# Flamingo-style block on eight cores: top-lag masking moves to GpSimd, and the second heads' weights go ahead of an aggregate

## The chip, the cores and the metric

The kernel runs on the 8 cores of one Trainium2 chip, one batch element per core; the cores do not talk to each other. The metric is the device time of the slowest core in microseconds. TensorE is PE below, VectorE is DVE, ScalarE is ACT, GpSimd is POOL, and SyncE (SP) issues all DMAs from one queue, in order.

## The reference

```python
# per batch element: x, ctx [256, 1024]; 8 heads of 128
def autocorrelation(Q, K, V):
    corr = ifft(fft(q) * conj(fft(k))).real          # over the 256 positions
    w, idx = top_k(corr, 11)                         # 11 largest lags of each channel
    w = softmax(w)
    out = sum(w_i * v[min(idx_i + pos, 255)] for i in range(11))
x = x + tanh(g_xattn) * autocorrelation(layernorm(x), ctx, ctx)
h = quantised(rmsnorm(layernorm(x)) * rms_weight)    # 8 bit, scale per token
gate, up = h @ quantised(Wg).T, h @ quantised(Wu).T  # weights: 8 bit, scale per row
out = quantised(silu(gate) * up) @ quantised(Wd).T
x = x + tanh(g_ffn) * out
```

## The kernel before, in words

The kernel has two jobs that run beside each other. One is the attention part: Fourier transforms as matmuls with constant tables, all in float32. The other is the quantising of the weights of the feed-forward part: 22 units of gate and up rows (128 rows of each, 1 MB) and 8 units of down rows (1.4 MB). Each unit is loaded by DMA, DVE takes the largest magnitude of each row (`largest_rows`, L841) and a reciprocal (L864), POOL rounds to bytes (L571, two instructions a unit), PE transposes (L1208), ACT widens to bf16 (L660). Each engine's program is a list written by hand, in which `weights(n)` means "bring this engine's share of the weight units up to unit n". The order of these calls against the attention steps is the schedule, and semaphores join the engines.

The attention part treats the eight heads as two groups of four, h = 0 and h = 1, called the first and the second heads below. For each group: spectra of keys, held values and queries; products (L894, L909, L911 on DVE); correlations (L1257 on PE); `correlations(h)` and `largest(h)` on DVE, which find the 11 largest of 256 lags with two rounds of `max` (8 values) and `match_replace`, and overwrite all 11 in a copy R with the number TAKEN; `exponents(h)` on ACT (W = exp(corr - max), L735). `keep(h)` on DVE (L951) zeroes every exponential whose lag was not taken and sums the rest in the same instruction, and a reciprocal of the sums follows (L956). ACT scales W by it (`normalise_weights`, L740), PE transposes W (L1266), ACT empties these, PE makes the spectra of the weights (`weight_spectra`, L1273). With them DVE makes `weighted(h)` (L966), POOL `key_products(h)` (L598) and `held_products(h)` (L605), and PE the two aggregates of the group, `aggregate(h, 0)` (L1282, L1285, eight matmuls) and `aggregate(h, 1)` (L1289, L1290, five matmuls). `residual(h, t)` on DVE (L975, L979) adds an aggregate to x.

PE's results go to four PSUM banks in turn in the order of the list `WORK`. After the second heads' residuals come the second layer norm (L1028), its inverse root on POOL (L630), the token scales (L1042 to L1054), and the rounding of the tokens on ACT (L780), with which the gate and up matmuls (L1346) can begin.

Gate and up units are loaded into 8 rooms: four of their own and four extra ones, which lie over attention tiles and are free only once those were read. `GU_ROOMS` says which unit goes to which room, `WD_ROOMS` the same for the down units; a load waits for the rounding of the unit that was in the room (or, for an extra room, for the attention step that reads last what lies there).

Of the kernel before, what the change touches and what calls it, by code (L numbers as in the profile page):

```python
# [31 lines left out]
TAKEN = -3.0e38  # L32
# [11 lines left out]
FIRST_EXTRA = 11  # L44
# [3 lines left out]
GU_ROOMS = [0, 1, 2, 3, 0, 1, 2, 3, 0, 1, 2, 4, 5, 6, 7, 3, 0, 1, 2, 4, 5, 6]  # L48
WD_ROOMS = ["U", 0, 2, "q2", 1, "U", 0, 2]
# [80 lines left out]
RMS_LOAD = 9  # L130
# [11 lines left out]
def _two(*names):  # L142
# [7 lines left out]
        + [("corr", 1, 1), ("corr", 1, 0)] + [("agg", 0, 0), ("agg", 0, 1)] + _two(("wt", 1),)  # L150
        + [("wf", 1, i) for i in range(4)] + [("agg", 1, 0), ("agg", 1, 1)]
# [38 lines left out]
def program(nc, io, out):  # L190
    ctx = ExitStack()
    with ctx:
# [24 lines left out]
        M1 = sb("M1", [P, HEADS, 8])  # L217
        M2 = sb("M2", [P, HEADS, 8])
# [32 lines left out]
        KS0, US0, S1_0 = (quarters(part(2 * D)) for _ in range(3))  # L251
        KS, US = [KS0, KS1], [US0, US1]
        kf = halves(part(D))
# [84 lines left out]
        mask_done = sem("mask_done")  # L338
# [141 lines left out]
        def _(sp):  # L480
            def load(u):
                if u == NI:

                    sp.wait_ge(tokens_rounded, NT)
                elif u == FIRST_EXTRA:

                    full(sp, "agg", 0, 1)
                    sp.wait_ge(u_swapped[1], 64)
# [47 lines left out]
            for u in range(5, RMS_LOAD):  # L536
# [5 lines left out]
            sp.wait_ge(mask_done, 2 * HEADS)  # L542
# [15 lines left out]
        def _(pool):  # L558
# [61 lines left out]
            full(pool, "agg", 0, 1)  # L620
            pool.wait_ge(u_swapped[1], 64)
            for words in floors(region[:, EXTRA_AT:EXTRA_AT + EXTRA * GU_ROOM]):
                pool.memset(words, FLOOR).then_inc(floors_set, 1)
            weights(9)
            key_products(1)
            held_products(1)
            weights(READY)
# [25 lines left out]
        def _(act):  # L653
# [82 lines left out]

            def normalise_weights(h):
                act.wait_ge(inverse_sum_done, h + 1)
                for n in range(HEADS):
                    act.activation(W[:, n, :], W[:, n, :], ACT.Copy, scale=rz[:, n:n + 1]).then_inc(weights_done, 1)  # L740

            def weight_spectra(h, step):
                if step == 0:
# [3 lines left out]
                    for i in range(2):  # L747
                        empty(WT[:, i, :], "wt", h, i)
# [11 lines left out]
            exponents(0)  # L760
            weights(2)
# [7 lines left out]
            exponents(1)  # L769
            weights(5)  # L770
# [51 lines left out]
        def _(dve):  # L822
# [7 lines left out]
            def largest_rows(u):  # L830

                if u == FIRST_EXTRA:
                    dve.wait_ge(floors_set, 4)
# [92 lines left out]
            def largest(h):  # L926

                if h == 1:
                    dve.wait_ge(mask_done, HEADS)
# [11 lines left out]

                link(dve.memset(M2[:, :, TOPK - 8:8], TAKEN), pad_done, h + 1)
                for n in range(HEADS):
                    dve.match_replace(R[:, n, :], M2[:, n, :], R[:, n, :], TAKEN).then_inc(taken16_done, 1)

            def keep(h):

                for n in range(HEADS):
                    dve.wait_ge(taken16_done, HEADS * h + n + 1)
                    dve.wait_ge(exp_done, HEADS * h + n + 1)  # L950
                    dve.scalar_tensor_tensor(out=W[:, n, :], in0=R[:, n, :], scalar=-1.0e38, in1=W[:, n, :],  # L951
                                             op0=ALU.is_lt, op1=ALU.mult, accum_out=Z[:, n:n + 1]).then_inc(mask_done, 1)
                dve.wait_ge(mask_done, HEADS * (h + 1))
                if h == 1:
                    dve.wait_ge(weights_done, HEADS)
                dve.reciprocal(rz[:, :], Z[:, :]).then_inc(inverse_sum_done, 1)  # L956
# [51 lines left out]
            keep(0)  # L1008
# [170 lines left out]
        def _(pe):  # L1179
# [81 lines left out]
            def weight_transposes(h):  # L1261
                pe.wait_ge(weights_done, HEADS * (h + 1))
                for half in range(2):
                    bank = use("wt", h, half)
                    for n in range(HEADS):
                        mm = pe.transpose(bank[:, n * P:(n + 1) * P], W[:, n, half * P:(half + 1) * P], ident[:, :])  # L1266
                    filled(mm, "wt", h, half)
# [191 lines left out]
```

## Time and profile before

| | us |
|---|---|
| median of 3 runs | 188.16 (188.07 to 188.91) |
| profiled execution, its own time | 188.64 |
| its span, slowest core (core 1) | 186.6 |
| spans of the other cores | 183.9 to 186.2 |
| busy in the span: DVE, PE, POOL, ACT | 154.9, 151.6, 115.5, 110.4 |

The span runs from the first to the last instruction of a core; the execution's own time has some 2 us more around it. A row of the timeline gives the start and the length of a run of equal instructions, and in square brackets the idle time of the engine before it with the instruction that ended it. Down to the token scales, near 94.5 us, the attention part and the first 12 weight units are worked on; from there to about 146 us the gate and up matmuls with the remaining units; then the down matmuls.

### The profile page before, as it was taken

To read this page: it belongs to the slowest core of one execution; us is meant where nothing else is said; L and a number is where in the kernel's file an instruction comes from. 1 tells how busy PE (TensorE), PEld (TensorE's weight loads), DVE (VectorE), ACT (ScalarE), POOL (GpSimd) and SP (SyncE) were. 2 spreads that over 40 slices of the span, in tenths; PEclk is the share of its full clock that TensorE was granted. 3 is DMA by queue.
4 is the path that set the end of the run, shared out by engine and by line. 5 is a ranking of instruction groups with operands and counts; after the bars stand their busy time and mean duration, and the time that the engine had idled before them with its cause. 6 is when DMAs were issued, how large, how long until landed. Compare 5 with 4: busy or idle time off the path is not lost.

```text
span 186.6 us, 2931 instructions; the slowest of 8 cores (183.9 to 186.6 us)
## 1 busy us (share of the span) xinstructions
PE 151.6 (81%) x1061; PEld 106.4 (57%) x1061; DVE 154.9 (83%) x244; ACT 110.4 (59%) x143; POOL 115.5 (62%) x109
## 2 busy tenths in 40 slices
PE   0395699479999985996049999999999876999994
PEld 0132465055844532442037998998777754789893
DVE  0268999999999499988699879999998789999353
ACT  2036246674515479203059799999479698737660
POOL 1010896019997029999919979999977705058800
PEclk9997898857988999988855999999999999999999
DMA  5899999592970499999996960887999800000132
GB/s 144 239 328 294 377 337 242 155 302 86 316 218 2 120 289 297 316 337 341 351 364 220 382 220 0 281 327 224 338 312 303 337 0 4 0 4 28 32 112 58
DMA packets 8781, 40.29 MB, mean 216 GB/s; under 512 B 1346, under 2 KB 3522, under 8 KB 5056
## 3 DMA queue, kind: packets, MB, share of 16 engines
q1 hardware_dynamic: 8768, 40.11, 66.0%
q8 instruction: 8, 0.13, 0.3%
q14 instruction: 5, 0.04, 0.1%
HBM read 37.49 MB, written 1.05 MB: 207 GB/s over the span
## 4 chain that ended last, share of the span: by engine, by line
PE 39%; DVE 36%; POOL 8%; issue 7%; ACT 5%; DMA 3%; DVEq 0%; POOLq 0%
DVE am L841 16%; PE work L1390 11%; PE work L1346 7%; POOL stage L571 5%; PE work L1226 3%; DMA region<-in_ctx 3%; PE work L1273 3%; DVE region L1067 3%; PE work L1282 2%; PE slots L1208 2%; PE work L1285 2%; PE work L1289 2%; PE work L1257 2%; DVE region L1138 2%; DVE region L1094 2%
## 5 line engine op out<-in xcount | busy, mean ns | idle before, releaser
L660 ACT ACTIVATE wT<-slots 128x2048 bf16<-128x2048 int8 (+1 forms) x22 | 40.1, 1863 | 15.0 <-PE slots L1208 15.0
L841 DVE TENSOR_REDUCE am<-raw 128x2 f32<-128x2050 f32 (+1 forms) x19 | 46.2, 2431 | 1.0 <-DVE region L894 0.2
L571 POOL TENSOR_SCALAR stage<-raw,rw 128x1024 int8<-128x1024 f32 x30 | 34.0, 1151 | 20.4 <-DVE rw L864 20.3
L1346 PE MATMUL work<-region,wT 128*128 128x256 bf16 (+1 forms) x352 | 42.1, 278 | 1.1 <-ACT region L801 1.1
L1346 PEld LDWEIGHTS work<-region,wT 128*128 128x128 bf16 (+1 forms) x352 | 34.8, 100 | 6.7 <-ACT region L801 1.9
L1226 PE MATMUL work<-region,const 128*128 128x512 f32 x28 | 18.2, 806 | 9.8 <-DVE region L885 9.8
L1390 PE MATMUL work<-region 128*128 128x128 bf16 x352 | 24.0, 220 | 1.3 <-ACT region L814 1.3
L841 DVE TENSOR_REDUCE am<-region 128x2 f32<-128x2050 f32 (+2 forms) x10 | 23.9, 2390 | 0.1
L1390 PEld LDWEIGHTS work<-region 128*128 128x128 bf16 x352 | 20.6, 98 | 4.7 <-ACT region L814 2.3
L709 ACT ACTIVATE region<-work 128x512 f32<-128x512 f32 x18 | 10.5, 595 | 19.0 <-PE work L1226 13.6
L1208 PE MATMUL slots<-ident,stage 128*128 128x128 f32 x86 | 14.8, 296 | 4.3 <-POOL stage L571 4.3
L671 ACT ACTIVATE region<-slots 128x2048 bf16<-128x2048 int8 x8 | 15.0, 1870 | 5.5 <-PE slots L1214 5.5
L575 POOL TENSOR_SCALAR stage<-raw,rw 128x2560 int8<-128x2560 f32 x5 | 12.0, 2396 | 9.9 <-DVE rw L867 9.9
L571 POOL TENSOR_SCALAR stage<-region,rw 128x1024 int8<-128x1024 f32 x13 | 15.3, 1189 | 4.3 <-DVE rw L864 4.1
L1208 PEld LDWEIGHTS slots<-ident,stage 128*128 128x128 f32 x86 | 11.0, 152 | 10.4 <-issue 3.7
L1226 PEld LDWEIGHTS work<-region,const 128*128 128x128 f32 x28 | 6.6, 252 | 18.0 <-DMA const<-in_fwd 7.7
L642 POOL TENSOR_TENSOR region<-region 128x256 f32<-128x256 f32 x20 | 14.6, 739 | 2.8 <-ACT region L801 2.6
L797 ACT ACTIVATE region<-region,am 128x256 f32<-128x256 f32 (+1 forms) x22 | 11.9, 542 | 6.6 <-DVE region L1067 5.1
L575 POOL TENSOR_SCALAR stage<-region,rw 128x2560 int8<-128x2560 f32 x3 | 7.2, 2399 | 6.3 <-DVE rw L867 6.2
L801 ACT ACTIVATE region<-work,am 128x256 f32<-128x256 f32 x20 | 10.7, 534 | 0.0
L1147 DVE SCALAR_TENSOR_TENSOR region<-work,cols,const 128x128 f32<-128x128 f32 x16 | 5.0, 346 | 5.5 <-ACT const L709 3.6
L598 POOL TENSOR_TENSOR region<-region 128x1024 f32<-128x1024 f32 x4 | 9.4, 2364 | 0.0
(122 smaller groups left out, 244.8 us busy)
## 6 DMA issues: line engine op xcount, KB each, us to landing
raw<-in_wgu SPq DMA_DIRECT2D x15, 1024.0 KB, 9.6
raw<-in_wd SPq DMA_DIRECT2D x5, 1376.0 KB, 10.2
region<-in_wgu SPq DMA_DIRECT2D x6, 1024.0 KB, 13.9
region<-in_wd SPq DMA_DIRECT2D x3, 1376.0 KB, 9.5
region<-in_ctx SPq DMA_DIRECT2D x2, 512.0 KB, 8.0
xl<-in_x SPq DMA_DIRECT2D x2, 512.0 KB, 8.4
region<-region SPq DMA_DIRECT2D x4, 256.0 KB, 4.4
out<-xl SPq DMA_DIRECT2D x7, 128.0 KB, 1.8
```

The costliest lines, as they stand in the source:

```text
L571: pool.tensor_scalar(to[:, g * D:(g + 1) * D], raw_gu(u)[:, g, :], rw[:, u, g:g + 1], QMAX, ALU.mult, ALU.mult).then_inc(rounded_by_pool, 1)
L575: pool.tensor_scalar(to[:, 0:WD_PACKED], src[:, 0:WD_PACKED], rw[:, u, 0:1], 1.0, ALU.mult, ALU.mult).then_inc(rounded_by_pool, 1)
L642: pool.tensor_tensor(hidden_tile(i), hidden_tile(i), gs[p % 2][:, i % 2, :], ALU.mult).then_inc(hidden_done, 1)
L660: act.activation(wT[:, u % WT_SLOTS].rearrange("p g (b e) n -> p (g b) e n", e=QUAD)[:, 0:blocks], slot_bytes(at, 0, blocks), ACT.Copy).th ...
L671: act.activation(quads[:, 0:4], slot_bytes(at, 0, 4), ACT.Copy).then_inc(slot_free, 1)
L797: act.activation(t, t, ACT.Silu, scale=am[0:n, i, 0:1]).then_inc(silu_done, 1)
L801: act.activation(hidden_tile(i), work[:, b, L:2 * L], ACT.Copy, scale=am[:, i, 1:2]).then_inc(freed("gu", i), 1)
L841: dve.tensor_reduce(am[:, u, 0:n], src, AX_X, ALU.max, apply_absolute_value=True).then_inc(row_max_done, 1)
L1208: mm = pe.transpose(dst[:, b, :], words[:, b * P:(b + 1) * P], ident[:, :])
L1226: filled(pe.matmul(use(name, h, i), table(first, i), src[:, i, :], start=True, stop=True), name, h, i)
L1346: mm = pe.matmul(bank[0:n, g * L:(g + 1) * L], w, qT[:, k, :], start=(k == 0), stop=(k == NK - 1))
L1390: mm = pe.matmul(work[:, b, t * P:(t + 1) * P], q2[0:n, i, t * P:(t + 1) * P], wdT[j % WDT_SLOTS][0:n, i, :], start=(i == 0), stop=(i == N ...
```

## The change

The masking. DVE no longer masks. POOL multiplies the exponentials by R itself: where a lag was taken, R holds TAKEN, now a power of two (-2^120), and elsewhere a correlation, which is nothing beside it. The emptying of the transposed weights on ACT divides by TAKEN. The sum of the 11 exponentials is made by itself: the 11 largest values, less the maximum, are written by DVE to a new tile `tops`, ACT takes their exponential in an instruction of its own, DVE adds them up and takes the reciprocal, between its second and third replacement. ACT scales each head's W once POOL has multiplied it; PE transposes head by head, both halves of one head and then the next, so both banks fill at the end.

The order. PE now makes the second heads' weight transposes and spectra ahead of `aggregate(0, 1)`. DVE brings three weight units (to 10) ahead of `weighted(1)` instead of two, and `residual(0, 1)` behind it. POOL has `keep(0)` and `keep(1)` in its list, and rounds unit 6 only behind `keep(1)`.

The rooms. Of the extra rooms two are free after `aggregate(0, 0)` and two after `aggregate(0, 1)`; before, all four after `aggregate(0, 1)`. The rooms are given out anew, from unit 10 on, and the load of the RMS weights goes from in front of unit 9 to in front of unit 12.

```diff
-TAKEN = -3.0e38
+TAKEN = -2.0 ** 120
-FIRST_EXTRA = 11
-GU_ROOMS = [0, 1, 2, 3, 0, 1, 2, 3, 0, 1, 2, 4, 5, 6, 7, 3, 0, 1, 2, 4, 5, 6]
-WD_ROOMS = ["U", 0, 2, "q2", 1, "U", 0, 2]
+GU_ROOMS = [0, 1, 2, 3, 0, 1, 2, 3, 0, 1, 4, 5, 2, 3, 0, 6, 7, 1, 4, 5, 2, 3]
+WD_ROOMS = ["U", 0, "q2", 1, 2, "U", 0, 1]
+FIRST_EXTRA, THIRD_EXTRA = GU_ROOMS.index(GU_SLOTS), GU_ROOMS.index(GU_SLOTS + 2)
-RMS_LOAD = 9
+RMS_LOAD = 12
...
-        + [("corr", 1, 1), ("corr", 1, 0)] + [("agg", 0, 0), ("agg", 0, 1)] + _two(("wt", 1),)
-        + [("wf", 1, i) for i in range(4)] + [("agg", 1, 0), ("agg", 1, 1)]
+        + [("corr", 1, 1), ("corr", 1, 0)] + [("agg", 0, 0)] + _two(("wt", 1),)
+        + [("wf", 1, i) for i in range(4)] + [("agg", 0, 1), ("agg", 1, 0), ("agg", 1, 1)]
...
@@ POOL
+            def keep(h):
+                for n in range(HEADS):
+                    pool.wait_ge(exp_done, HEADS * h + n + 1)
+                    pool.wait_ge(taken16_done, HEADS * h + n + 1)
+                    pool.tensor_tensor(W[:, n, :], W[:, n, :], R[:, n, :], ALU.mult).then_inc(kept_done, 1)
...
             fold_second()
+            weights(3)
+            keep(0)
             weights(5)
             key_products(0)
             held_products(0)
+            weights(6)
+            keep(1)
             weights(7)
@@ ACT
+            def top_exponents(h):
+                act.wait_ge(shifted_done, h + 1)
+                act.activation(tops[:, :, :], tops[:, :, :], ACT.Exp).then_inc(top_exps_done, 1)
...
                 for n in range(HEADS):
+                    act.wait_ge(kept_done, HEADS * h + n + 1)
                     act.activation(W[:, n, :], W[:, n, :], ACT.Copy, scale=rz[:, n:n + 1]).then_inc(weights_done, 1)
...
-                        empty(WT[:, i, :], "wt", h, i)
+                        act.activation(WT[:, i, :], full(act, "wt", h, i), ACT.Copy,
+                                       scale=1.0 / TAKEN).then_inc(freed("wt", h, i), 1)
@@ DVE
+                dve.tensor_tensor(tops[:, :, :], M[:, :, 0:TOPK], M[:, :, 0:1].broadcast_to([P, HEADS, TOPK]),
+                                  ALU.subtract).then_inc(shifted_done, 1)
                 link(dve.memset(M2[:, :, TOPK - 8:8], TAKEN), pad_done, h + 1)
                 for n in range(HEADS):
                     dve.match_replace(R[:, n, :], M2[:, n, :], R[:, n, :], TAKEN).then_inc(taken16_done, 1)
-
-            def keep(h):
...
-                    dve.scalar_tensor_tensor(out=W[:, n, :], in0=R[:, n, :], scalar=-1.0e38, in1=W[:, n, :],
-                                             op0=ALU.is_lt, op1=ALU.mult, accum_out=Z[:, n:n + 1]).then_inc(mask_done, 1)
...
-                dve.reciprocal(rz[:, :], Z[:, :]).then_inc(inverse_sum_done, 1)
+                    if n == 1:
+                        dve.wait_ge(top_exps_done, h + 1)
+                        link(dve.tensor_reduce(Z[:, :], tops[:, :, :], AX_X, ALU.add), sum_done, h + 1)
+                        dve.reciprocal(rz[:, :], Z[:, :]).then_inc(inverse_sum_done, 1)
...
             largest(0)
-            keep(0)
...
             largest(1)
-            keep(1)
             residual(0, 0)
+            weights(10)
+            weighted(1)
             residual(0, 1)
-            weights(9)
-            weighted(1)
@@ PE
             aggregate(0, 0)
             weights(6)
-            aggregate(0, 1)
             weight_transposes(1)
             weights(7)
             weight_spectra(1)
+            aggregate(0, 1)
             weights(9)
```

On PE, behind the transposes of unit 5, the program before has the second aggregate of the first heads (L1289 and L1290) in front of the second heads' weight transposes (L1266) and spectra (L1273):

```order
14 L1208 MATMUL slots<-ident,stage 128x128 x4
15 L1289 MATMUL work<-region,const 128x512 x4
16 L1290 MATMUL work<-region,const 128x512
17 L1266 MATMUL work<-ident,region 128x128 x8
18 L1208 MATMUL slots<-ident,stage 128x128 x4
19 L1273 MATMUL work<-region,const 128x512 x4
20 L1208 MATMUL slots<-ident,stage 128x128 x8
21 L1282 MATMUL work<-region,const 128x512 x4
```

In the changed program the same lines are numbered 1232 (units), 1293 (weight transposes), 1301 (spectra), 1317 and 1318 (the second aggregate) and 1310 (the third):

```order
14 L1232 MATMUL slots<-ident,stage 128x128 x4
15 L1293 MATMUL work<-ident,region 128x128 x8
16 L1232 MATMUL slots<-ident,stage 128x128 x4
17 L1301 MATMUL work<-region,const 128x512 x4
18 L1317 MATMUL work<-region,const 128x512 x4
19 L1318 MATMUL work<-region,const 128x512
20 L1232 MATMUL slots<-ident,stage 128x128 x8
21 L1310 MATMUL work<-region,const 128x512 x4
```

The five matmuls of the second aggregate moved from in front of the transposes to behind the spectra; nothing was added or removed.

On POOL, from the second heads' fold on, the program before has the roundings of units 1 to 4 (L571), the key and held products, and the roundings of units 5 and 6:

```order
16 L571 TENSOR_SCALAR stage<-raw,rw 128x1024 x8
17 L598 TENSOR_TENSOR region<-region 128x1024 x2
18 L605 TENSOR_TENSOR region<-region 128x1024 x2
19 L571 TENSOR_SCALAR stage<-raw,rw 128x1024 x4
20 L623 MEMSET region 128x4 x2
```

In the changed program the roundings are L581, the products L615 and L622, and the new multiplies L608:

```order
16 L581 TENSOR_SCALAR stage<-raw,rw 128x1024 x4
17 L608 TENSOR_TENSOR region<-region 128x256 x4
18 L581 TENSOR_SCALAR stage<-raw,rw 128x1024 x4
19 L615 TENSOR_TENSOR region<-region 128x1024 x2
20 L622 TENSOR_TENSOR region<-region 128x1024 x2
21 L581 TENSOR_SCALAR stage<-raw,rw 128x1024 x2
22 L608 TENSOR_TENSOR region<-region 128x256 x4
23 L581 TENSOR_SCALAR stage<-raw,rw 128x1024 x2
24 L644 MEMSET region 128x2 x2
```

Four multiplies stand behind unit 2 and four between units 5 and 6.

## Rows read from the trace of the kernel before

**Rows 1.** Busy time by stage, core 1: PE, PEld, DVE, ACT, POOL; granted clock; DMA.

```profile
62.50:95.00 32.50, 21.64 (x63) 9.95 (x61) 26.64 (x38) 12.07 (x11) 23.95 (x19) 0.90 0.97 313
95.00:137.00 42.00, 40.46 (x340) 35.55 (x341) 39.39 (x38) 36.48 (x46) 36.74 (x38) 0.92 0.74 258
```

**Rows 2.** Timeline of DVE, first heads: start, length, engine, line.

```profile
34.32 0.41 DVE L951 SCALAR_TENSOR_TENSOR region<-region 128x256 f32<-128x256 f32 x1
...
36.02 1.23 DVE L909 TENSOR_TENSOR region<-work,region 128x1024 f32<-128x1024 f32 x1
```

**Rows 3.** Timeline of DVE, second heads.

```profile
58.58 1.15 DVE L951 SCALAR_TENSOR_TENSOR region<-region 128x256 f32<-128x256 f32 x1
...
60.91 0.75 DVE L975 SCALAR_TENSOR_TENSOR xl<-work,tanhs,xl 128x512 f32<-128x512 f32 x1
...
64.72 0.75 DVE L975 SCALAR_TENSOR_TENSOR xl<-work,tanhs,xl 128x512 f32<-128x512 f32 x1 [2.22 <-PE work L1290]
...
66.23 2.27 DVE L841 TENSOR_REDUCE am<-raw 128x2 f32<-128x2050 f32 x1
```

**Rows 4.** Timeline of PE, from the second aggregate to the last.

```profile
59.69 4.06 PE L1289 MATMUL work<-region,const 128*128 128x512 f32 x8
...
64.44 1.04 PE L1266 MATMUL work<-ident,region 128*128 128x128 f32 x8
...
65.79 3.70 PE L1273 MATMUL work<-region,const 128*128 128x512 f32 x8
...
73.79 3.60 PE L1282 MATMUL work<-region,const 128*128 128x512 f32 x8
...
80.96 4.38 PE L1289 MATMUL work<-region,const 128*128 128x512 f32 x8
```

**Rows 5.** Timeline of DVE, core 1: the last two residuals and the variances.

```profile
81.28 0.75 DVE L975 SCALAR_TENSOR_TENSOR xl<-work,tanhs,xl 128x512 f32<-128x512 f32 x1 [0.38 <-PE work L1285]
...
86.49 0.75 DVE L975 SCALAR_TENSOR_TENSOR xl<-work,tanhs,xl 128x512 f32<-128x512 f32 x1 [0.34 <-PE work L1290]
...
91.93 0.16 DVE L1042 TENSOR_TENSOR cols<-cols 128x2 f32<-128x2 f32 x1 [1.70 <-POOL cols L630]
```

**Rows 6.** The same on core 2: last residual and variances.

```profile
86.38 0.75 DVE L975 SCALAR_TENSOR_TENSOR xl<-work,tanhs,xl 128x512 f32<-128x512 f32 x1 [0.75 <-PE work L1290]
...
90.33 0.16 DVE L1042 TENSOR_TENSOR cols<-cols 128x2 f32<-128x2 f32 x1 [0.61 <-POOL cols L630]
```

**Rows 7.** Timeline of POOL: roundings, key products, roundings, inverse root.

```profile
55.07 4.40 POOL L571 TENSOR_SCALAR stage<-raw,rw 128x1024 int8<-128x1024 f32 x4
...
73.43 4.68 POOL L598 TENSOR_TENSOR region<-region 128x1024 f32<-128x1024 f32 x2
...
82.71 5.36 POOL L571 TENSOR_SCALAR stage<-raw,rw 128x1024 int8<-128x1024 f32 x4
...
91.19 0.71 POOL L630 TENSOR_TENSOR cols<-cols,minus_half 128x2 f32<-128x2 f32 x1
```

**Rows 8.** POOL's products of 128x256: ns least, median, most; first and last start.

```profile
L642 POOL TENSOR_TENSOR region<-region x20: 727/741/747, 106.6 to 144.7; 128x256 f32<-128x256 f32 x20
```

**Rows 9.** PE in three stretches, core 4, then 5: busy, clock, DMA share, GB/s.

```profile
65.34:69.50 4.16, 4.16 (x10) 0.81 1.02 237
...
72.24:77.00 4.76, 4.76 (x9) 0.72 0.99 306
77.00:80.40 3.40, 3.40 (x9) 1.00 1.00 313
```

**Rows 10.** A tiny DVE instruction.

```profile
92.12 0.16 DVE L1043 TENSOR_TENSOR cols<-cols 128x2 f32<-128x2 f32 x1
```

**Rows 11.** Loads: count, KB each, us from issue to landing.

```profile
raw<-in_wgu SPq DMA_DIRECT2D x15, 1024.0 KB, 9.6
```

**Rows 12.** Down units 1 and 2: SP's issues, and DVE's reading of unit 2.

```profile
115.42 2.51 SPq L498 DMA_DIRECT2D raw<-in_wd  x2
...
133.29 3.01 DVE L841 TENSOR_REDUCE am<-raw 128x1 f32<-128x2752 f32 x1
```

More of the change, by code:

```diff
@@ L216, in program @@
         cols = sb("cols", [P, 64])
-        M1 = sb("M1", [P, HEADS, 8])
-        M2 = sb("M2", [P, HEADS, 8])
+        M = sb("M", [P, HEADS, 16])
+        M1, M2 = M[:, :, 0:8], M[:, :, 8:16]
+        tops = sb("tops", [P, HEADS, TOPK])
         nmax = sb("nmax", [P, HEADS])
@@ L250, in program @@
         ck = part(2 * D).rearrange("p (h t c) -> p h t c", h=2, t=NT)
-        KS0, US0, S1_0 = (quarters(part(2 * D)) for _ in range(3))
+        KS0 = quarters(part(2 * D))
+        kf = halves(part(D))
+        US0, S1_0 = (quarters(part(2 * D)) for _ in range(2))
         KS, US = [KS0, KS1], [US0, US1]
-        kf = halves(part(D))
         qf_room = part(D)
@@ L337, in program @@
         exp_done = sem("exp_done")
-        mask_done = sem("mask_done")
+        shifted_done = sem("shifted_done")
+        top_exps_done = sem("top_exps_done")
+        sum_done = sem("sum_done")
+        kept_done = sem("kept_done")
         inverse_sum_done = sem("inverse_sum_done")
@@ L485, in load @@
                 elif u == FIRST_EXTRA:
+                    full(sp, "agg", 0, 0)
+                    sp.wait_ge(u_swapped[1], 64)
+                elif u == THIRD_EXTRA:
                     full(sp, "agg", 0, 1)
-                    sp.wait_ge(u_swapped[1], 64)
                 elif rounded_over(u):
@@ L535, in _ @@
             swap_held(0)
-            for u in range(5, RMS_LOAD):
+            for u in range(5, 9):
                 load(u)
@@ L540, in _ @@
                 sp.dma_start(gates[:, n:n + 1], io[name].partition_broadcast(P)).then_inc(gate_in, 16)
-            sp.wait_ge(mask_done, 2 * HEADS)
+            for u in range(9, RMS_LOAD):
+                load(u)
+            sp.wait_ge(kept_done, 2 * HEADS)
             sp.dma_start(w_rms, io["w_rms"].partition_broadcast(P)).then_inc(rms_in, 16)
@@ L618, in _ @@
             held_products(0)
+            weights(6)
+            keep(1)
             weights(7)
-            full(pool, "agg", 0, 1)
+            full(pool, "agg", 0, 0)
             pool.wait_ge(u_swapped[1], 64)
-            for words in floors(region[:, EXTRA_AT:EXTRA_AT + EXTRA * GU_ROOM]):
+            for words in floors(region[:, EXTRA_AT:EXTRA_AT + 2 * GU_ROOM]):
                 pool.memset(words, FLOOR).then_inc(floors_set, 1)
@@ L626, in _ @@
             held_products(1)
+            full(pool, "agg", 0, 1)
+            for words in floors(region[:, EXTRA_AT + 2 * GU_ROOM:EXTRA_AT + 4 * GU_ROOM]):
+                pool.memset(words, FLOOR).then_inc(floors_set, 1)
             weights(READY)
@@ L760, in _ @@
             exponents(0)
+            top_exponents(0)
             weights(2)
@@ L769, in _ @@
             exponents(1)
+            top_exponents(1)
             weights(5)
@@ L830, in largest_rows @@
             def largest_rows(u):
-                if u == FIRST_EXTRA:
-                    dve.wait_ge(floors_set, 4)
+                if u in (FIRST_EXTRA, THIRD_EXTRA):
+                    dve.wait_ge(floors_set, 4 if u == FIRST_EXTRA else 6)
                 if u < NI:
@@ L928, in largest @@
                 if h == 1:
-                    dve.wait_ge(mask_done, HEADS)
+                    dve.wait_ge(kept_done, HEADS)
                 for n in range(HEADS):
@@ L1261, in weight_transposes @@
             def weight_transposes(h):
-                pe.wait_ge(weights_done, HEADS * (h + 1))
                 for half in range(2):
[L1264 to L1267, printed above, removed]
+                    use("wt", h, half)
+                for n in range(HEADS):
+                    pe.wait_ge(weights_done, HEADS * h + n + 1)
+                    for half in range(2):
+                        b, _ = work_use("wt", h, half)
+                        mm = pe.transpose(work[:, b, n * P:(n + 1) * P], W[:, n, half * P:(half + 1) * P], ident[:, :])
+                        if n == HEADS - 1:
+                            filled(mm, "wt", h, half)
             def weight_spectra(h):
```

6 lines of the change are left out of this document (removed).

## The prediction, made before the changed kernel ran

> **What bounds the kernel now.** I read the stages first [rows 1]. From 95 to 137 us VectorE (DVE) is busy 39.4 of 42 us. From 62.5 to 95 us nobody is full: DVE has 26.6 of 32.5 us, GpSimd (POOL) 24.0, TensorE (PE) 21.6. This is the end of the attention part, so a chain through several engines sets its length, and from 95 us on every engine's work hangs on the token scales that close it. I expect a gain there to reach the end of the kernel whole, and read the chain in time order.
>
> DVE picks the 11 largest lags of the first four heads, masks with four two-input instructions, and goes on at 36.02 [rows 2]. For the second four the mask starts at 58.58 and DVE goes on at 60.91; the first of the four took 1.15 us where the usual is 0.41 [rows 2, 3]. Then DVE waits 2.22 us for PE, which does the first heads' second aggregate from 59.69 to 64.44, and only then the second heads' weight transposes and, from 65.79, their spectra [rows 3, 4]. PE then has little to do up to 73.79, because the products that the next aggregates read come after the spectra. DVE's last residual, behind the last aggregate, stands at 86.49 and its first step on the variances at 91.93, after 1.70 us of waiting for POOL, whose rounding of weights ran to 91.2 [rows 4, 5, 7].
>
> **The change, part by part.** Times are core 1's, the slowest core: span 186.6 us, own time 188.64, so 2.04 lies around the span, and that execution is 0.48 above the median of 188.16.
>
> *First heads.* Removed from DVE: 36.02 less 34.32 is 1.70. Added: a subtraction of 128x44, a reduction of it to 128x4, and the reciprocal moved between the replacements. A tiny instruction is 0.16 [rows 10], so three are at least 0.5; at the 0.41 of a 128x256 instruction they are 1.2. I take 0.7 for their size nearer to the tiny one: DVE is 1.0 ahead (0.5 to 1.2). The multiplies go to POOL, which is idle there until DVE has the next weight unit; four at 0.74 [rows 8] start with the first replacement and end near 36.5. PE's transposes wait for DVE's next products anyway. That both halves of the transposed weights now fill together costs PE up to 0.75, hidden by the four weight units that DVE reduces meanwhile; without that cover, 0.75.
>
> *Second heads.* Removed from DVE: 60.91 less 58.58, 2.33. Added 0.7, and perhaps a wait. The 1.15 of the first masking instruction against 0.41 was beside a POOL rounding that ended at 59.5 [rows 3, 7]; the new subtraction also reads two SBUF tensors, and stands beside the rounding of one unit. So it pays 0 to 0.75; I take 0.4. The Trainium skill, "GPSIMD Engine Reference", section "8. Key points", says that GpSimd shares its SBUF interfaces with VectorE and contends with instructions there that have two SBUF inputs or run in a 2-port mode. That rule speaks against the change: by it alone the subtraction would pay the whole 0.75, by the usual row nothing, and the sum would move by 0.35 either way; the long row agrees with it.
> DVE is then 1.0 + 2.33 − 0.7 − 0.4 = 2.2 ahead.
>
> *The weights' way to PE.* The first of the last four replacements (0.4 each, in front of 58.58) ended at 57.4; 1.0 earlier by the first heads and 0.6 later by the subtraction it ends at 57.0. POOL multiplies at 0.74 and is the slower of the two: done at 60.0 (57.0 + 2.96). ScalarE scales the last head by 60.5, PE transposes it by 60.8. What holds PE next is the weight unit that now stands behind the multiplies on POOL: two instructions of 1.10 [rows 7], 62.2, and PE's last transposes of it end at 62.7. The spectra start at 62.7 instead of 65.79: 3.1 ahead.
>
> *PE from there.* Spectra 3.70 (four matmuls), the moved aggregate 4.75 (five), two units of transposes 0.9 (1.35 for the twelve between 64.44 and 65.79, so 0.45 for four), the third aggregate 7.17 (eight), the last 5.45 (five) [rows 4]. In all 22 matmuls of 512 columns in 21.07 us, 0.96 each, and 0.9: the last ends at 84.7. So of the 3.1 us only 1.7 is left at the last residual (84.8 for 86.49), since the moved aggregate (4.75) replaces a nearly idle stretch of 4.3 that still needs 0.9.
> Do its inputs come in time? DVE: the first residual starts behind the first aggregate (59.69 less 0.45 for a unit's transposes, and some 0.3 earlier: 58.9) and ends 1.55 later; three units at 2.4 (the first of 66.23 took 2.27, and a reciprocal), 67.7, weighted products 70.1, needed at 72.1. POOL: units to 67.5, key and held products 9.3 (73.43 to 82.71), 76.8; needed one by one from 75.6 and 79.4. Both hold by 2 us or more [rows 3, 7]. DVE then has slack of 1 to 2 us, so the third weight unit moved ahead of the products costs nothing; with no slack it would cost its 2.4.
>
> *Behind the last residual.* POOL's last roundings end at 83.5 to 85.3 (three units at 2.2, as from 55.07, to 2.8, as from 82.71) [rows 7], before the variances at 86.7. Core 1 needs 5.44 from the residual to the step on the variances, 1.70 of it waiting; core 2, where POOL was free sooner, 3.95 [rows 5, 6]. The 1.5 between them is gained: POOL's lead over PE pays it.
>
> *Loads.* The norm's weights no longer stand ahead of units 9 to 11 in the DMA queue, and the first extra rooms open behind the first aggregate (59) and not the second (64.4), so loads come earlier; a load takes about 10 us to land [rows 11], and each of units 9 to 12 is needed 6 us or more after its issue into an idle queue. Late in the kernel the second down unit waits for the rounding of one unit more: it went at 117.6 and will go some 3.6 us later, about 121 on the old scale; DVE wants it at 133.29 [rows 12], over 12 us later, so at nothing; if it landed late, 1 to 2 us.
>
> *Sum.* 1.7 + 1.5 = 3.2 on core 1. The time is that of the slowest of eight cores. On core 5, after waits, PE's four matmuls took 4.76 us at a granted clock of 0.72, where four at 1.00 took 3.40 [rows 9]. The changed kernel has one such wait, before 62.7, and with eight cores one of the later ones is likely to pay part of the 1.36: I subtract 0.4. So 2.8: 185.8 for this execution, **185.4** for the median.
>
> **Rivals.**
> *PE at its slower pace (chance 0.16).* Core 4's four spectra took 4.16 at 0.81, 1.04 each [rows 9]. 22 at that are 22.9, 1.8 more than in the sum. Left is 1.4: 186.8. For it: long 512-column stretches show 0.81 in several rows; against: no core shows it throughout.
> *PE at full pace (0.12).* 22 at 0.85 are 18.7, 2.4 less; but DVE needs 5.2 from the third residual to the last (81.28 to 86.49) [rows 5] and is ready at 77.5, so no earlier than 82.7: gain 3.8 + 1.5 = 5.3, 182.9; with part of it 183.5.
> *No change (0.17).* The multiplies are slow or held up by DVE (each of eight at twice 0.74 puts 3 us into the way to PE), or the moved rooms make a later unit late by 2 us; either eats the 2.8: 187.5 to 188.5. Against: 20 such multiplies lay within 0.727 to 0.747 beside DVE work [rows 8].
> *Slower (0.07).* The wait before 62.7 drops PE to its lower level of 1.2 GHz for the stretch behind it. Each matmul there costs 0.85 more; it decides from the fourth (3.2 / 0.85), and all nine of spectra and moved aggregate would cost 7.7, 192.6. For it is core 5's 4.76; against, that there only part of four matmuls was slow. The Trainium skill, "TensorE: Matmul & The Clock Gate", section "HAM oscillation — how this bites in real kernels", tells of exactly such waits between bursts that start each burst cold; core 5's row agrees for its first matmuls.
>
> **How the numbers follow.** The forecast has 0.48, its own range 184.4 to 186.5. The range for 8 in 10 reaches over the full and slow pace and into no change: 183.4 to 187.6; outside are the slower case and edges of the others. A change of under 0.5% (0.9 us, so 187.2 to 189.1) is about what a measurement of this kernel can't tell from none. Faster by more: 0.48 + 0.12 + 0.16 = 0.76; within: 0.17; slower: 0.07.
>
> **What would show it.** No masking instruction on DVE, and DVE's last replacement of the second heads near 58.5. POOL's four multiplies at 0.74 from 57. PE's second spectra near 62.7, then nine matmuls in one run, the third aggregate at 72, the last ending near 84.7. No wait of 1.70 for POOL's power. From the token scales to the end the same distance as before. Wrong if PE's clock is under 0.77 from 62 to 85 us (21.1 + 3.2 us for 22 matmuls of 0.85), if the multiplies take over a microsecond, or if DVE waits for loads after 95 us.

## The result, and the profile after

The changed kernel took 186.01 us (median of 4, 185.54 to 186.72), the kernel before in the same comparison 188.53 (4 runs). The ratio is 0.988 (95% interval 0.985 to 0.992): faster by 2.2 us, 2.5 by the medians; forecast were 185.4 and 2.8. (In some executions the cores of one die or of both run at a lower granted clock and end some per cent later; ratios, means and readings of single cores here go by the others.) In the profiled execution the spans of the eight cores are 180.4 to 184.2 us where they were 183.9 to 186.6; their mean went from 185.11 to 182.09, 3.0 us. The slowest core gained 2.4, less than the mean, and why is the main thing to see here.

The stages on the slowest core, now core 4 (columns as in [rows 1]):

```profile
62.50:95.00 32.50, 24.92 (x62) 11.57 (x61) 26.06 (x37) 12.60 (x10) 23.30 (x20) 0.81 0.99 318
95.00:137.00 42.00, 41.27 (x354) 36.22 (x353) 39.31 (x37) 36.78 (x49) 38.79 (x39) 0.94 0.72 235
```

From 62.5 to 95 us PE went from 21.6 to 24.9 us busy, at a granted clock of 0.81 and not 0.90. DVE, second heads and behind:

```profile
55.86 0.20 DVE L974 TENSOR_TENSOR tops<-M 128x44 f32<-128x44 f32 x1
...
56.92 0.19 DVE L981 TENSOR_REDUCE Z<-tops 128x4 f32<-128x44 f32 x1
57.14 0.18 DVE L982 RECIPROCAL rz<-Z 128x4 f32<-128x4 f32 x1
...
58.23 0.75 DVE L1001 SCALAR_TENSOR_TENSOR xl<-work,tanhs,xl 128x512 f32<-128x512 f32 x1
...
71.77 0.75 DVE L1001 SCALAR_TENSOR_TENSOR xl<-work,tanhs,xl 128x512 f32<-128x512 f32 x1 [1.91 <-PE work L1318]
...
80.26 0.75 DVE L1001 SCALAR_TENSOR_TENSOR xl<-work,tanhs,xl 128x512 f32<-128x512 f32 x1 [2.13 <-PE work L1313]
...
85.48 0.75 DVE L1001 SCALAR_TENSOR_TENSOR xl<-work,tanhs,xl 128x512 f32<-128x512 f32 x1 [0.27 <-PE work L1318]
...
89.30 0.16 DVE L1066 TENSOR_TENSOR cols<-cols 128x2 f32<-128x2 f32 x1 [0.60 <-POOL cols L654]
```

The masks are gone and the three new instructions take 0.57 together [rows 2, 3]. DVE waits for PE at each of the last three residuals; from the last residual to the variances it needs 3.82 us, where core 1 needed 5.44 and core 2 3.95 [rows 5, 6]. PE on the same core:

```profile
58.73 1.16 PE L1293 MATMUL work<-ident,region 128*128 128x128 f32 x6 [1.29 <-ACT region L769]
60.14 0.44 PE L1293 MATMUL work<-ident,region 128*128 128x128 f32 x2 [0.25 <-ACT region L769]
60.79 0.41 PE L1232 MATMUL slots<-ident,stage 128*128 128x128 f32 x2 [0.21 <-POOL stage L581]
61.79 0.44 PE L1232 MATMUL slots<-ident,stage 128*128 128x128 f32 x2 [0.59 <-POOL stage L581]
62.07 5.29 PE L1301 MATMUL work<-region,const 128*128 128x512 f32 x8
67.20 3.60 PE L1317 MATMUL work<-region,const 128*128 128x512 f32 x8
...
72.36 3.60 PE L1310 MATMUL work<-region,const 128*128 128x512 f32 x8
75.80 4.32 PE L1313 MATMUL work<-region,const 128*128 128x512 f32 x8
79.95 4.38 PE L1317 MATMUL work<-region,const 128*128 128x512 f32 x8
84.15 1.22 PE L1318 MATMUL work<-region,const 128*128 128x512 f32 x2
```

The order is the new one, and from 62.07 there is no gap; before, these spectra stood behind the aggregate, at 65.79 [rows 4]. But the four spectra (eight records for four matmuls) took 5.29 us; on cores 6 and 7, at a clock of 1.00, they took 3.60, and on cores 0 to 3, mostly at 0.81, 4.30 to 4.38. In front of them stand four short waits, and the clock of the spectra's first two microseconds was low:

```profile
62.00:64.00 2.00, 2.00 (x5) 0.53 1.00 328
64.00:67.00 3.00, 3.00 (x6) 0.75 1.00 284
67.00:72.00 5.00, 5.00 (x16) 1.00 1.01 316
```

(The columns: stretch, length, PE busy, granted clock, DMA.) 0.53 is nearly the lower of PE's two levels, 1.2 GHz. Core 5 entered its spectra at 0.56 as well, was at 1.00 two microseconds later, and took 4.50. The slowest core is the one that paid most. By estimate from these rows its 184.2 would be 182.5 with spectra of 3.60, inside the others' range, and 183.3 with 4.38, still the slowest: so the low level explains a good part of its lag, and not surely all. POOL's multiplies:

```profile
L608 POOL TENSOR_TENSOR region<-region x8: 726/730/742, 32.7 to 58.8; 128x256 f32<-128x256 f32 x8
```

They take what such products took before [rows 8].

### The profile page after: what moved, and what is told of

Read it like the earlier page. It is cut to its first block, busy times and chain, and to the rows that moved or that the text cites. A ratio compares the mean times of both kernels' runs of the same rounds, so it can differ in the third digit from the quotient of the medians.

```text
span 184.2 us, 2933 instructions; the slowest of 8 cores (180.4 to 184.2 us)
## 1 busy us (share of the span) xinstructions
PE 149.7 (81%) x1061; PEld 106.5 (58%) x1061; DVE 152.1 (83%) x232; ACT 111.0 (60%) x145; POOL 120.2 (65%) x119
## 4 chain that ended last, share of the span: by engine, by line
PE 40%; DVE 33%; DMA 8%; issue 6%; ACT 5%; POOL 4%; SPq 2%; DVEq 0%; POOLq 0%
DVE am L873 13%; PE work L1418 11%; PE work L1374 7%; DMA raw<-in_wgu 4%; PE work L1317 4%; DMA xl<-in_x 4%; PE work L1281 3%; PE work L1301 3%; PE slots L1232 3%; DVE region L1091 3%; POOL stage L581 2%; PE work L1313 2%; DVE region L1162 2%; PE work L1250 2%; DVE region L1118 2%
## 5 line engine op out<-in xcount | busy, mean ns | idle before, releaser
L873 DVE TENSOR_REDUCE am<-raw 128x2 f32<-128x2050 f32 (+2 forms) x20 | 47.4, 2372 | 1.6 <-DMA raw<-in_wgu 0.8
L581 POOL TENSOR_SCALAR stage<-raw,rw 128x1024 int8<-128x1024 f32 x31 | 34.3, 1120 | 13.9 <-DVE rw L896 13.3
L873 DVE TENSOR_REDUCE am<-region 128x2 f32<-128x2050 f32 (+1 forms) x9 | 22.7, 2520 | 0.1
L1250 PE MATMUL work<-region,const 128*128 128x512 f32 x28 | 14.6, 665 | 9.6 <-DMA const<-in_fwd 7.5
L733 ACT ACTIVATE region<-work 128x512 f32<-128x512 f32 x14 | 8.2, 595 | 16.9 <-PE work L1250 12.4
L1232 PE MATMUL slots<-ident,stage 128*128 128x128 f32 x86 | 14.2, 292 | 3.7 <-POOL stage L581 3.7
L1250 PEld LDWEIGHTS work<-region,const 128*128 128x128 f32 x28 | 5.6, 214 | 16.2 <-DMA const<-in_fwd 7.5
L581 POOL TENSOR_SCALAR stage<-region,rw 128x1024 int8<-128x1024 f32 x12 | 13.3, 1122 | 0.2 <-DVE rw L896 0.2
L1301 PE MATMUL work<-region,const 128*128 128x512 f32 x16 | 10.7, 830 | 0.6 <-ACT region L777 0.6
```

The lines of the kernel that those rows point to most:

```text
L581: pool.tensor_scalar(to[:, g * D:(g + 1) * D], raw_gu(u)[:, g, :], rw[:, u, g:g + 1], QMAX, ALU.mult, ALU.mult).then_inc(rounded_by_pool, 1)
L873: dve.tensor_reduce(am[:, u, 0:n], src, AX_X, ALU.max, apply_absolute_value=True).then_inc(row_max_done, 1)
L1232: mm = pe.transpose(dst[:, b, :], words[:, b * P:(b + 1) * P], ident[:, :])
L1250: filled(pe.matmul(use(name, h, i), table(first, i), src[:, i, :], start=True, stop=True), name, h, i)
L1301: filled(pe.matmul(use("wf", h, i), table(C_FWD, i % 2), WT[:, i // 2, :], start=True, stop=True), "wf", h, i)
```

## The experiments

Times were taken in three groups, each on one chip with the kernel before beside it. The time of the slowest of eight cores moves by about a microsecond from run to run, so the mean span over the cores, averaged over 3 to 16 executions of a kernel, is given too; its standard error is 0.06 to 0.12 us (e7 0.22, e8 0.16).

| kernel | mean span | less before | ratio of times (95%) |
|---|---|---|---|
| before, group 1 | 183.79 | | |
| e1 masking only | 182.47 | -1.32 | 0.994 (0.989 to 1.000) |
| e2 order and rooms only | 183.14 | -0.65 | 0.999 (0.993 to 1.004) |
| e3 unit 6 behind the spectra | 181.42 | -2.37 | 0.991 (0.988 to 0.995) |
| e4 changed kernel again | 181.84 | -1.95 | 0.992 (0.988 to 0.996) |
| before, group 2 | 183.65 | | |
| e6 PE kept busy | 180.25 | -3.40 | 0.983 (0.977 to 0.989) |
| e7 multiplies twice | 186.12 | +2.47 | 1.017 (1.008 to 1.026) |
| e8 transposes half by half | 181.57 | -2.08 | 0.993 (0.988 to 0.998) |
| before, group 3 | 183.62 | | |
| e9 PE kept busy twice | 180.75 | -2.87 | 0.988 (0.984 to 0.992) |
| e10 PE kept busy, unit 6 behind | 179.45 | -4.17 | 0.980 (0.975 to 0.984) |
| e11 RMS weights first | 182.34 | -1.28 | 1.000 (0.997 to 1.002) |
| e12 as e6 | 180.48 | -3.14 | 0.984 (0.981 to 0.988) |

Tables of means over cores below are of the profiled execution, in us: start of the second spectra, their length, start of the last residual, start of the variances.

**e1 and e2: the two halves of the change.** e1 is the changed kernel with the old order, rooms and load order:

```diff
-            weight_transposes(1)
-            weights(7)
-            weight_spectra(1)
             aggregate(0, 1)
+            weight_transposes(1)
+            weights(7)
+            weight_spectra(1)
...
             residual(0, 0)
-            weights(10)
-            weighted(1)
             residual(0, 1)
+            weights(9)
+            weighted(1)
...
```

> The changed kernel's masking (POOL multiplies, sums of the 11 largest, transposes head by head) with the order, the rooms and the place of the RMS weights as before. Theory A, the last residual and with it the time are set by PE's way through aggregates and spectra: DVE ends the second heads' replacements 2 to 2.5 us earlier but waits for the second aggregate as long as it is ahead (the wait of 2.22 us grows to 4 or more), the spectra start as before at 65 to 66, time 0 to 0.6 us below before, ratio 0.997 to 1.000. Theory B, DVE's work sets the time: 2.2 us less DVE work is 2.2 us less time, ratio 0.988.

e2 is the changed kernel with `keep(h)` back on DVE, and unit 6 on POOL without multiplies in front of it:

```diff
             largest(1)
+            keep(1)
             residual(0, 0)
...
-            weights(6)
-            keep(1)
             weights(7)
...
```

> The changed kernel with the masking back on DVE (four two-input instructions with an accumulated sum) and unit 6 rounded on POOL without multiplies in front; order of PE, DVE and the rooms as changed. Theory A: the second heads' weights are ready 2 to 2.5 us later than in the changed kernel, but PE no longer waits for unit 6's rounding, so the spectra start at 63.5 to 64.5 (changed kernel: 60.97 to 62.42 over the cores) and the time is 1 to 2.3 us above the changed kernel, ratio to before 0.993 to 1.000. Theory B, the order alone brings the gain (DVE's masking was hidden): time within 0.5 us of the changed kernel, ratio 0.988 to 0.990.

| | spectra | length | last residual | variances |
|---|---|---|---|---|
| e1 | 62.49 | 3.70 | 83.39 | 88.42 |
| e2 | 63.65 | 4.90 | 85.58 | 89.38 |
| e4 | 61.89 | 5.12 | 84.00 | 87.81 |

1.32 and 0.65 add up to the 1.95 of the whole, within the error of about 0.2. Both of my theories missed on e1: masking alone is worth neither nothing nor 2.2. e2 came out as its theory A: spectra at 63.65, 1.3 us more mean span than e4. There PE waits for the masked weights on every core, 3.3 to 3.4 us; on core 0:

```profile
61.27 1.59 PE L1293 MATMUL work<-ident,region 128*128 128x128 f32 x8 [3.41 <-ACT region L764]
```

e4 was expected at a ratio of 0.985 to 0.992 and came out at its edge, 0.992. e1 keeps POOL's late rounding (5.03 us from the last residual to the variances against 3.81 in e2 and e4: those 1.2 us come from the order), and it starts the spectra 0.6 later than e4 but runs them at full level, so that its last residual is even earlier than e4's. So the halves do touch each other, and the sum hides it.

**e5: the kernel before, with a profile.**

> The kernel before, with a profile, beside the others. With masking alone 1.3 us of the changed kernel's 1.9 us of mean core span were there, with the order alone 0.65. Theory A2: which chain is last at the second spectra depends on PE's clock. Where PE runs at 1.00 it ends the second aggregate at 61 and the weights' way over DVE's masks (about 62.3) is last, so masks moved off DVE pay even in the old order; where it runs at 0.81 the aggregate (63 to 64) is last and they do not. So in cores of this run at 1.00 from 50 to 60 us, ACT's scaling of the last head ends after PE's second aggregate; in cores near 0.81 before it. Theory B: DVE's work is last in both, then the wait for the second aggregate on DVE is under 0.5 us everywhere.

Cores 0, 1 and 4 to 7 are read (2 and 3 took 194 us). PE, then ACT's scaling, on core 0:

```profile
56.77 3.60 PE L1289 MATMUL work<-region,const 128*128 128x512 f32 x8
60.20 1.02 PE L1290 MATMUL work<-region,const 128*128 128x512 f32 x2
61.45 1.09 PE L1266 MATMUL work<-ident,region 128*128 128x128 f32 x8 [0.23 <-ACT region L740]
62.86 3.70 PE L1273 MATMUL work<-region,const 128*128 128x512 f32 x8
```

```profile
59.70 1.70 ACT L740 ACTIVATE region<-region,rz 128x256 f32<-128x256 f32 x4 [2.33 <-DVE rz L956]
```

The same five matmuls took 4.75 us in the profile I predicted from [rows 4]; here they take 4.45, the eight in front of them 7.1, and PE is done at 61.2. ACT ends at 61.4, so PE waits 0.23 us for the weights, and 0.21 to 0.24 on all six cores; all six ran at a granted clock of 1.00 from 50 to 60 us. In the first profile PE came from the aggregate at 64.44 and ACT had scaled the last head by 62.74. So what arrives last changes as A2 said. Theory B's sign stands here too, since DVE waits only 0.17 to 0.20 us for the second aggregate; against B is the first profile, where it waited 1.4 to 2.2.

But those 0.23 us are all that the second heads' masks can cost in front of the transposes, and e1 starts its spectra 0.8 us earlier than these six cores (62.49 for 63.31). Of this 0.7 is there at the first aggregate already (49.16 for 49.84): DVE reaches the products behind the first heads' masks 0.9 us earlier (34.24 for 35.15). From the first aggregate to the spectra the two kernels need nearly the same, 13.3 and 13.5 us. So the rows say that e1 gains mostly by the first heads' masks. The two profiles are of different chips, and no run moves those masks alone, so this share is read and not tested.

**e6 and e12: is the low level at the spectra caused by PE's waits?** Matmuls that nobody reads fill them:

```diff
             weights(6)
+            for columns in (512, 256):
+                pe.matmul(use("wt", 1, 0)[:, 0:columns], table(C_FWD, 0), const[:, 0:columns], start=True, stop=True)
             weight_transposes(1)
+            for _ in range(2):
+                pe.matmul(use("wf", 1, 0)[:, 0:2 * P], table(C_FWD, 0), const[:, 0:2 * P], start=True, stop=True)
             weights(7)
```

> The changed kernel with matmuls that nobody reads in PE's two waits ahead of the second heads' spectra: one of 512 and one of 256 columns in front of the weight transposes, two of 256 behind them. Theory A (PE's lower level, entered after its wait for the weights, costs 1.5 us on the mean core: four spectra matmuls in 5.1 us and not 3.6): the spectra take 3.6 to 3.9 us on nearly all cores, mean core span 1.0 to 1.5 us below the changed kernel's, ratio to before 0.982 to 0.987. Rival: the clock's fall is not tied to the wait, or the added matmuls delay the transposes: spectra as long as before or later by up to 0.5 us, ratio 0.989 to 0.994.

> The kernel of e6 again beside the others: ratio to before 0.980 to 0.986, spectra 3.6 us on nearly all cores.

In e4 four of eight cores ran the spectra in 5.8 to 6.4 us, two in 4.6 to 4.7, two in 3.60; core 3, by stretches (columns as above, with the number of instructions in round brackets and the GB/s of DMA last):

```profile
56.00:60.00 4.00, 2.01 (x10) 0.91 0.85 342
60.00:62.00 2.00, 1.66 (x6) 0.50 1.07 430
62.00:64.00 2.00, 2.00 (x4) 0.50 1.02 328
64.00:66.00 2.00, 2.00 (x3) 0.50 1.03 213
66.00:70.00 4.00, 4.00 (x10) 0.99 1.02 193
```

In e12, core 0, with 4.05 of 5 us busy ahead of the spectra:

```profile
56.00:61.00 5.00, 4.05 (x20) 1.00 0.92 298
61.00:65.00 4.00, 3.87 (x15) 1.00 1.03 332
65.00:81.00 16.00, 16.00 (x45) 1.00 0.99 279
```

All sixteen cores of e6 and e12 ran the spectra in 3.60; on the same two chips the kernels without the fillers took 4.17 (e8) and 5.00 (e11) on the mean. The start hardly moved (61.40 and 61.49 against 61.89, of which 0.3 was there at the first residual), the last residual came at 82.28 and 82.38 (e4 84.00), and against the kernel before the mean span gained 3.40 and 3.14 instead of 1.95. That is theory A of e6. So with the waits filled the low level is gone, and it costs the changed kernel 1.2 to 1.5 us of mean span. The waits do not bring it each time: cores 0 and 5 of e4 had the same four (for instance 1.74, 0.25, 0.21 and 0.59 us on core 0), stood at 1.00 and took 3.60. The Trainium skill, "TensorE: Matmul & The Clock Gate", section "HAM oscillation — how this bites in real kernels", describes bursts that start cold after waits; the 0.50 of core 3 behind its waits agrees.

**e3 and e10: unit 6 behind the spectra.**

```diff
             weight_transposes(1)
-            weights(7)
             weight_spectra(1)
+            weights(7)
             aggregate(0, 1)
```

> The changed kernel with PE's transposes of unit 6 moved from in front of the second heads' spectra to behind them. Theory A, the rounding of unit 6 behind the multiplies holds PE's spectra back: they start when ACT has emptied the transposed weights, 0.6 to 1 us earlier, and as PE is busy from there to the last residual, that residual and the end come 0.6 to 1 us earlier than in the changed kernel, ratio to before 0.982 to 0.986. Rival: the spectra start earlier but PE's clock enters them lower, or the key products on POOL become the wait: no gain, ratio as the changed kernel's, 0.987 to 0.990.

e10 is this with the matmuls of e6 as well.

> The kernel of e6 with PE's transposes of unit 6 behind the second spectra, as in e3. In e3 the spectra started 1.1 us earlier than in the changed kernel, but took 5.46 us and not 5.12, and little was gained. Theory: with PE kept at its upper level the earlier start (0.5 to 1.1 us) is kept whole, spectra 3.6 to 3.8 long, last residual 0.5 to 1.0 us earlier than in e6, ratio to e6 0.994 to 0.997. Rival: the weighted products on DVE (three weight units ahead of them) or the key products on POOL are last then and take it back: within 0.3 us of e6.

e3 started the spectra at 60.75 (1.1 us earlier), but they took 5.46; the last residual came at 83.68 (0.3 earlier), the mean span 0.4 lower. That was both sides of the expectation: the start moved as theory A said and the level took most of it, as the rival said. With the level kept (e10), spectra at 60.70 and the last residual at 81.33 on the mean of seven cores (without core 3, where DVE had its first load only at 8.94 us and not at 4.08 as on core 2, and everything behind it is late), against 61.49 and 82.38 in e12; the mean span is 1.0 below e12's. e10 is the best of all: 0.980 of the time before.

**e7: every multiply twice.**

```diff
...
+                    pool.tensor_tensor(spare[:, n, :], W[:, n, :], R[:, n, :], ALU.mult).then_inc(spare_done, 1)
                     pool.tensor_tensor(W[:, n, :], W[:, n, :], R[:, n, :], ALU.mult).then_inc(kept_done, 1)
```

> The changed kernel with every multiply of POOL made twice, the first into a tile that nobody reads: 2.8 us more on POOL for each four heads. Theory A: for the second heads it stands on the way to the spectra, which start 2.8 us later (near 64.7), PE is the last from there, and mean core span and time grow by 2.3 to 2.9 us, to the level of the kernel before or over it (ratio 0.999 to 1.008); for the first heads it is hidden. Rival: POOL's multiplies are off the path (PE bound by its clock or by the aggregates): growth under 1 us.

The second spectra start at 65.59, 3.7 us later than in e4, and the mean span is 4.4 us above the changed kernel's (+2.47 and -1.95 against the kernel before). POOL stands on the way to the spectra, as theory A said. Both numbers are over its 2.8 and 2.3 to 2.9, since its other half missed: the 2.8 us more in the first heads were not hidden. On core 1 PE waits for the last head:

```profile
36.79 1.59 PE L1298 MATMUL work<-ident,region 128*128 128x128 f32 x6 [3.81 <-DVEq L951]
39.06 0.69 PE L1298 MATMUL work<-ident,region 128*128 128x128 f32 x2 [0.68 <-ACT region L774]
40.52 6.40 PE L1306 MATMUL work<-region,const 128*128 128x512 f32 x8 [0.77 <-ACT region L782]
46.76 0.60 PE L1237 MATMUL slots<-ident,stage 128*128 128x128 f32 x4
```

Their spectra start at 40.5 and take 6.4, and the first residual comes at 58.82 and not 57.89 (means over the cores), 0.9 us later; 2.8 and 0.9 are the 3.7 at the second spectra. Why the mean span grew by 0.7 more than that stays open.

**e8: transposes half by half.**

```diff
-                for n in range(HEADS):
-                    pe.wait_ge(weights_done, HEADS * h + n + 1)
-                    for half in range(2):
+                pe.wait_ge(weights_done, HEADS * (h + 1))
+                for half in range(2):
+                    for n in range(HEADS):
...
```

> The changed kernel with the weight transposes in the old manner: after all four heads are ready, the first half of all, then the second. For the second heads the unit's transposes follow and wait for POOL anyway, so the spectra start as in the changed kernel or up to 0.3 us later; for the first heads they start up to 0.7 us earlier, under cover of DVE. Expected: within 0.4 us of the changed kernel in mean core span. Rival: overlapping transposes with the scaling is worth the 1 us that eight transposes take: 0.6 to 1 us slower.

Spectra at 61.69, -2.08 against -1.95: the same within the error, and within the 0.4 us expected. The head-by-head order is worth nothing measurable here.

**e9: the second wait kept busy too.**

```diff
             dst = slot("q", 0)
+            pe.wait_ge(mean_sq_eps_done, 1)
+            for _ in range(3):
+                pe.matmul(use("s"), table(C_FWD, 0), const[:, 0:512], start=True, stop=True)
```

> The kernel of e6 (matmuls that nobody reads in PE's waits ahead of the second spectra) with three more of 512 columns while DVE and ACT make the token scales, before the transposes of the tokens. In e6 PE was idle there for 8.2 us and then ran at 0.50: eight transposes of units in 1.91 us and not 1.04, the first gate matmuls 2.74 and not 1.91. Theory: at 1.00 the first gate pair is done 1.5 to 2.5 us earlier; DVE waited 0.8 to 0.9 and 1.29 for the first two pairs, so 0.8 to 1.6 us off the time, ratio to e6 0.991 to 0.996. Rival: DVE's reductions of units 12 to 16 are the bound there and the wait only moves: within 0.4 us of e6.

It gained nothing (-2.87 against -3.14 of e12). The transposes came at full level (1.04 for eight, core 4), but:

```profile
89.33 4.68 PE L1359 MATMUL work<-const 128*128 128x512 f32 x6 [5.11 <-DVE cols L1068]
93.84 0.60 PE L1364 MATMUL slots<-ident,region 128*128 128x128 f32 x4
94.28 0.38 PE L1324 MATMUL work<-ident,cols 128*128 128x128 f32 x2
94.49 1.04 PE L1232 MATMUL slots<-ident,stage 128*128 128x128 f32 x8
96.56 1.91 PE L1381 MATMUL work<-region,wT 128*128 128x256 bf16 x16 [1.03 <-ACT region L817]
```

The fillers themselves ran at the low level (4.68 for three) and up to 93.9, and PE then waited 1.03 for ACT. The wait only moved, as the rival said: DVE had its first gate pair without the wait of 0.90 that core 4 has in e12, but the second wait stayed at 1.29. Whether DVE's reductions are the bound, as the rival has it, e9 does not settle, because the fillers were also too long: they ended 2.7 us behind the last token scale (91.2), where in e12 PE's first transposes of the tokens start 1.2 us behind it (90.00 for 88.83).

**e11: the RMS weights first.**

```diff
-RMS_LOAD = 12
+RMS_LOAD = 9
```

> The changed kernel with the load of the RMS weights in front of unit 9 again, where it waits for the second heads' multiplies (59.6) before units 9 to 11 may load. DVE reads unit 9 at 64.5 in the changed kernel, 4.5 us after that; a megabyte lands some 4 us after its issue if nothing is ahead of it, but 0.5 MB are. Theory (loads have slack everywhere): within 0.3 us of the changed kernel. Rival (the place of this load was needed): DVE waits 1 to 3 us for unit 9, but as it has 2 us of slack before the last residuals, 0 to 1.5 us slower.

The rival was right. On core 3 unit 9 is issued only behind the multiplies,

```profile
58.98 0.33 SPq L553 DMA_DIRECT2D region<-in_w_rms  x1
59.35 0.43 SPq L501 DMA_DIRECT2D raw<-in_wgu  x1
```

and DVE waits for it (us in total, times, longest):

```profile
DVE am L873 <- DMA raw<-in_wgu: 5.4, 2, 5.0
```

On the others the longest wait is 2.4 to 4.1 us, so longer than even the rival's 1 to 3. The mean span is -1.28 (changed -1.95), and the time no better than before (1.000); the slowest core of the profile (184.5) is this core 3, the one with the longest wait.

## Where the prediction was right and where it was off, step by step

- *Stage and chain.* The gain arose between 30 and 90 us and was passed on but for 0.3 us: from the last token scale to the end core 4 needs 92.4 us, core 1 before 92.1. On the mean of the cores it was passed on whole (2.9 at the variances, 3.0 at the end).
- *First heads, 1.0 (0.5 to 1.2).* Over the cores the next products start at 34.13 and not 35.30: 1.2, the upper end; the three instructions take 0.57 and not 0.7.
- *Second heads, 2.2 in all.* The first residual came 2.4 earlier (57.80 for 60.20). The price I put on the subtraction was right in size (0.4 on the mean) but sits in two places: on six cores it took 0.48 and not 0.20; on cores 3 and 4 the negated maximum, a 128x4 instruction on DVE that the kernel before has too, took 1.06 and 0.81 in place of 0.28, beside POOL's rounding. That it came to the same is luck: the place was not foreseen.
- *The weights' way.* Spectra forecast at 62.7; 62.07 on core 4, 61.69 on the mean, 3.0 earlier than before (forecast 3.1). It waits for unit 6's rounding, as written; e3 and e10 show that this wait is real.
- *PE from there.* 22 matmuls and two units forecast at 22.0, end 84.7. Core 4 took 23.3, the last residual stands at 85.48 and not 84.8. From start to start the spectra needed 5.13 (forecast 3.70), the moved aggregate 4.29 (4.75), the third 7.59 (7.17), so errors of both signs are in the sum. The granted clock of core 4 from 62 to 85 us was 0.85, above the 0.77 that was named as a sign of being wrong. On the mean of the cores the last residual is 1.67 earlier; forecast 1.7.
- *Behind the last residual, 1.5.* 3.82 us on every core; 1.6 less than core 1 before. On the mean of the cores 1.2, since three of the eight (2, 5 and 7) had waited only 0.6 us for POOL.
- *The low level at the spectra, 0.4.* This is the mis-sized term. The sum had the spectra at 3.70; on the slowest core they took 5.29, 1.6 more. It was the rival "slower" in part: two cores of eight entered low in the profile of the changed kernel (0.53 and 0.56), and on the chip of e4 the spectra were longer than 3.60 on six of eight. I had priced it as a chance on one core; it is a cost of the change itself, since it made PE wait for POOL and ACT ahead of its longest burst, and filling those waits gave back 1.2 to 1.5 us.
- *From slowest core to slowest core.* At the last residual 1.0 us was gained (86.49 to 85.48; forecast 1.7), behind it 1.6 (1.5), from the token scales on 0.3 was lost (nothing): 2.4 of span, where 1.7 + 1.5 - 0.4 is 2.8. The mean of the cores, 3.0, is near the 3.2 of the sum without the 0.4.
- *What the prediction did not see.* It took the masks' place in the old order from one profile, where core 1's PE ran at 0.81 from 51 to 62 us. Where PE ran at 1.00 the second heads' masks came last, though by 0.23 us only (e5), and the masking alone gave 1.3 us, mostly by way of the first heads as far as the rows show. The split into 1.3 and 0.65 was measured on chips whose cores, as far as read, stood at 1.00 there; what it is at 0.81 no run shows.
- *Loads.* At nothing, as forecast (core 4 waited 0.41 us once, for unit 5); e11 shows that this holds only because the RMS weights' load was moved.
- *First heads on POOL.* "Near 36.5" and hidden: they ended at 35.5, and e7 shows that 2.8 us more there cost 0.9.

## What to carry to other kernels

When work is taken off one engine and a short wait appears in front of a long run of matmuls, look at the granted clock of that run: here 1,280 columns that nobody reads, two and a half matmuls' worth, gave twice what the reordering gave (1.2 to 1.5 us against 0.65). Before you say that something is hidden, look at it at both clocks of the engine that hides it, and on several cores. And when a load waits for a late event, ask what stands behind it in the same queue.

## What the runs showed of the hardware

A tiny DVE instruction can be held by GpSimd. The negated maximum, 128x4 with one input, took 0.81 us on core 4 of the changed kernel and 1.06 on core 3, where 0.28 is usual at this place. POOL's first rounding instruction on core 4 runs from 52.98 to 54.1, and the held instruction ends at 54.12, with it:

```profile
53.31 0.81 DVE L967 TENSOR_SCALAR nmax<-M 128x4 f32<-128x4 f32 x1
52.98 2.22 POOL L581 TENSOR_SCALAR stage<-raw,rw 128x1024 int8<-128x1024 f32 x2
```

On the other six cores it starts 0.2 us ahead of the rounding and is not held; there the subtraction, two microseconds later, is (0.48 for 0.20). So a shift of DVE against POOL by some tenths of a us was enough to move this from one instruction to another.

GpSimd's multiply of 128x256 takes 0.73 us beside DVE's replacements, as such products took elsewhere (0.74) [rows 8]. And a matmul of 512 float32 columns takes 0.86 us from start to start at a granted clock of 1.00 (72.36 to 75.80 for four on core 4), 1.04 at 0.81 (75.80 to 79.95), and 1.47 in the mean of four that start at 0.50 (61.13 to 67.02 on core 3 of e4).
